# Two-layer attention kernel: the work and loads ahead of the first batch put in another order, the second weight product taken from split weights

## The diff under test

The first loads come in pieces: wk1 and wq1 in four chunks of rows each, x of batch 0 in four. M1 is summed with the chunk as the outer loop, over four PSUM halves. Of batch 0, the norm, q, k and V now stand ahead of M2. ScalarE makes the high parts of the layer 0 weights. wv1 and wp1 are loaded later and split, and M2 is made by three fp32r products behind the scores of slot 0, into `ops` and `tps`. wp0 is loaded behind the eight stores of the split wq0 and wk0. The main loop is unchanged, but for a wait for M2's low parts ahead of its first transposes.

```diff
 sync:
-            load(wk1_raw, wk1, M1)
-            load(wq1_raw, wq1, M1)
+            for k in range(KT):
+                for dst, w in ((wk1_raw, wk1), (wq1_raw, wq1)):
+                    sp.dma_start(dst[:, k, :], w[k * P:(k + 1) * P, :]).then_inc(m_chunk[k], 16)
...
-            sp.dma_start(xin[:], x[0]).then_inc(x_in, 16)
+            for k in range(KT):
+                sp.dma_start(xin[:, k, :], x[0, :, k, :]).then_inc(x0_in[k], 16)
             load(raw[WQ0], wq0, WQ0)
             load(raw[WK0], wk0, WK0)
-            load(raw[WP0], wp0, WP0)
-            load(wv1_raw, wv1, M2)
-            load(wp1_raw, wp1, M2)
             load(raw[WV0], wv0, WV0)
...
+            store_qk(WK0)
+            store_qk(WQ0)
+            load(raw[WP0], wp0, WP0)
+            sp.wait_ge(w_lo[M1], KT - 2)
+            for i in range(2):
+                sp.wait_ge(s_free[i], 1)
+            store_whole(M1, M1_D, m1_out)
+            sp.wait_ge(wqk_in, 32)
+            sp.wait_ge(qk_out[WK0], QK_OUT)
+            load(wv1_raw, wv1, WV1)
+            load(wp1_raw, wp1, WP1)
+            sp.wait_ge(wv_in, 16)
+            store_whole(WV0, WV_D, w_out)
 tensor:
-            product(wk1_raw, wq1_raw)
...
+            for k in range(KT):
+                pe.wait_ge(m_chunk[k], 32)
+                for c in range(KT):
+                    last = mm(m1_dst[c], wk1_raw[:, k, c * P:(c + 1) * P], wq1_raw[:, k, :],
+                              start=k == 0, stop=k == KT - 1)
...
             by_vector(tps[0][:, 0:KT], wq1_raw, BK1)
             by_vector(tps[0][:, KT:2 * KT], wk1_raw, BQ1)
...
+            pe.wait_ge(wqk_in, 32)
+            channel_units([pro_unit(0), pro_unit(1)], wqk, (P, 0),
+                          [(n, k, k + 1 if n == 0 else None) for k in range(KT) for n in range(2)])
             pe.wait_ge(w_in[WP0], 16)
             by_vector(tps[1][:, 0:KT], raw[WP0], BV0).then_inc(p_mm, 1)
-            pe.wait_ge(w_in[M2], 32)
-            pe.wait_ge(w_lo[M1], KT)
-            product(wv1_raw, wp1_raw)
-            pe.wait_ge(p_vec, 7)
-            by_vector(tps[0][:, 0:KT], wp1_raw, BV1).then_inc(p_mm, 1)
-            pe.wait_ge(p_vec, 8)
-            pe.wait_ge(wqk_in, 32)
-            channel_unit(pro_unit(0), wqk, P, 0)
-            channel_unit(pro_unit(1), wqk, 0)
             pe.wait_ge(wv_in, 16)
             v_units([pro_unit(2 + n) for n in range(MT // 2)], wbig[0])
+            pe.wait_ge(w_in[WP1], 16)
+            pe.wait_ge(p_vec, 6)
+            by_vector(tps[0][:, 0:KT], wp1_raw, BV1).then_inc(p_mm, 1)
             scores0(0, 0)
+            pe.wait_ge(p_vec, 8)
...
+            for n in (WV1, WP1):
+                pe.wait_ge(w_lo[n], KT)
+            for c in range(KT):
+                split_mm(m2_dst[c], [[part_of(WV1, a, k)[:, c * P:(c + 1) * P] for a in range(2)] for k in range(KT)],
+                         [[part_of(WP1, l, k) for l in range(2)] for k in range(KT)]).then_inc(p_mm, 1)
             for b in range(B):
...
                         scores0(b, d + 1)
+                    if b == 0 and d == 0:
+                        pe.wait_ge(w_lo[M2], KT)
                     transposes(b * T_BATCH + 2 * d, att(b, 2 * d), 2 * d)
 scalar:
+            weight_hi(WQ0)
+            weight_hi(WK0)
...
+            weight_hi(WP0)
+            next_v_out(pro_unit(2), 0)
+            act.wait_ge(m1_out, 16)
+            weight_hi(WV1)
+            next_v_out(pro_unit(3), 1)
+            weight_hi(WP1)
```

More of the change, by code:

```diff
@@ L189, in attention_blocks @@
         w1_raw = at("w1_raw", [P, KT, 2 * C], KT * N)
+        wk_place = at("wk_place", [P, 2 * KT * C], KT * N, F32R)
         wv_place = at("wv_place", [P, 2 * KT * C], 2 * KT * N, F32R)
+        w0_raw = at("w0_raw", [P, 2, KT, C], 2 * KT * N)
         p_odd = at("p_odd", [P, MT, HALF], 2 * KT * N)
         xn = at("xn", [P, 2, KT, N], 3 * KT * N, F32R)
-        w_raw = at("w_raw", [P, 4, KT, C], 3 * KT * N)
+        w_raw = at("w_raw", [P, 2, KT, C], 3 * KT * N)
         xa = at("xa", [P, KT, N], 3 * KT * N)
@@ L293, in attention_blocks @@
         c_in = sem("c_in")
[L295 to L299, removed]
+        WQ0, WK0, WV0, WP0, WV1, WP1, M1, M2 = range(8)
+        w_in = [sem(f"{n}_in") for n in ("wq0", "wk0", "wv0", "wp0", "wv1", "wp1")]
+        w_hi = [sem(f"{n}_hi") for n in ("wq0", "wk0", "wv0", "wp0", "wv1", "wp1", "m1", "m2")]
+        w_lo = [sem(f"{n}_lo") for n in ("wq0", "wk0", "wv0", "wp0", "wv1", "wp1", "m1", "m2")]
+        m_chunk = [sem(f"wk1_wq1_in{k}") for k in range(KT)]
+        x0_in = [sem(f"x0_in{k}") for k in range(KT)]
+        qk_out = [sem("wq0_out"), sem("wk0_out")]
+        m1_out = sem("m1_out")
         w_out = sem("w_out")
@@ L400, in attention_blocks, with part_of @@
         wv1_raw, wp1_raw = halves(w1_raw[:])
[L401 to L405, removed]
+        raw = {WQ0: w_raw[:, 0], WK0: w_raw[:, 1], WV0: w0_raw[:, 0], WP0: w0_raw[:, 1], WV1: wv1_raw, WP1: wp1_raw}
+        kq_late = split_place(kq[:, 4:8, :].rearrange("p a n -> p (a n)"))
+        lo_place = split_place(wv_place[:])
+        split = {WQ0: kq_late, WK0: split_place(wk_place[:]), WV0: wbig[0], M1: wbig[1], WP0: kq_late,
                  M2: split_place(y[:].bitcast(F32R).rearrange("p k n -> p (k n)"))}
         scales = {WQ0: SCALE0, M1: SCALE1}
-        QK_OUT, W_OUT = 2 * 16 * PAIRS, 16 * (PAIRS + 2)
+        m1_dst = [sps[c // 2][:, c % 2 * HALF:(c % 2 + 1) * HALF] for c in range(KT)]
+        m2_dst = [ops[0][:], ops[1][:], tps[0][:], tps[1][:]]
+        QK_OUT, W_OUT = 16 * PAIRS, 16 * (PAIRS + 1)
+        def part_of(n, l, k):
+            if n in (WV1, WP1):
+                return (wbig[1], lo_place)[l][:, n - WV1, k, :]
+            return split[n][:, l, k, :]
         @block.sync
@@ L413, in load @@
                 sp.dma_start(dst, w.rearrange("(k p) n -> p k n", p=P)).then_inc(w_in[n], 16)
-            load(wk1_raw, wk1, M1)
-            load(wq1_raw, wq1, M1)
-            for dst, a in ((vec, vectors), (idn, ident), (gm, gmean)):
+            for k in range(KT):
+                for dst, w in ((wk1_raw, wk1), (wq1_raw, wq1)):
+                    sp.dma_start(dst[:, k, :], w[k * P:(k + 1) * P, :]).then_inc(m_chunk[k], 16)
+            for dst, a in ((vec, vectors), (gm, gmean), (idn, ident)):
@@ L418, in _, with blocks_of @@
                 sp.dma_start(dst[:], a).then_inc(c_in, 16)
-            sp.dma_start(xin[:], x[0]).then_inc(x_in, 16)
+            for k in range(KT):
+                sp.dma_start(xin[:, k, :], x[0, :, k, :]).then_inc(x0_in[k], 16)
             load(raw[WQ0], wq0, WQ0)
             load(raw[WK0], wk0, WK0)
-            load(raw[WP0], wp0, WP0)
-            load(wv1_raw, wv1, M2)
-            load(wp1_raw, wp1, M2)
             load(raw[WV0], wv0, WV0)
+            def blocks_of(n):
+                return split[n].bitcast(F32).rearrange("p l k n -> p (l k) n")
@@ L427, in _, with columns_of @@
+            def columns_of(n):
+                return slice((n == WK0) * P, (n == WK0) * P + P)
             for n in (WQ0, WK0):
                 sp.wait_ge(w_lo[n], KT)
[L429 to L432, removed]
+                sp.dma_start(wqk[:].bitcast(F32).rearrange("p l k n -> p (l k) n")[:, :, columns_of(n)],
+                             blocks_of(n)[:, :, 0:P]).then_inc(wqk_in, 16)
@@ L433, in _, with store_qk @@
+            def store_qk(n):
                 for p in range(PAIRS):
                     dst = WQK_D[p].rearrange("p (a n) -> p a n", a=2 * KT)
-                    sp.dma_start(dst[:, :, cols], src[:, :, p * P:(p + 1) * P]).then_inc(qk_out, 16)
+                    sp.dma_start(dst[:, :, columns_of(n)], blocks_of(n)[:, :, p * P:(p + 1) * P]).then_inc(qk_out[n], 16)
             def store_whole(n, dst, sem):
                 sp.dma_start(dst, split[n].bitcast(F32).rearrange("p l k n -> p (l k n)")).then_inc(sem, 16)
-            sp.wait_ge(w_lo[M1], KT)
@@ L441, in _ @@
-            store_whole(M1, M1_D, w_out)
+            store_qk(WK0)
[11 more added lines that the diff above has]
+            store_whole(WV0, WV_D, w_out)
@@ L442, in _ @@
+            sp.wait_ge(qk_out[WQ0], QK_OUT)
+            sp.wait_ge(s_ready[1], 1)
+            sp.dma_start(wqkf, WQK_D[1]).then_inc(wqk_in, 16)
             sp.wait_ge(w_lo[WP0], KT)
@@ L447, in _ @@
                 sp.dma_start(WP_D[p].rearrange("p (l n) -> p l n", l=2), src[:, :, p, :]).then_inc(w_out, 16)
[L448 to L452, removed]
+            sp.wait_ge(w_lo[M2], KT)
             store_whole(M2, M2_D, y_out)
-            sp.wait_ge(qk_out, QK_OUT)
+            sp.wait_ge(m1_out, 16)
             def inverse_out(c, slot):
@@ L492, in store @@
                 sp.dma_start(out[b, :, c, cols], y[:, c, cols]).then_inc(y_out, 16)
-            next_first(pro_unit(1))
             sp.wait_ge(w_out, W_OUT)
@@ L577, in by_vector @@
                 return ins
[L579 to L584, removed]
             def s_take(unit):
@@ L739, in last_projection @@
```

(108 more changed lines are left out.)

## The program it belongs to

```python
# layer 0: 8 heads of 64 channels
xn  = group_norm(x)                              # 32 groups
q, k, v = split(einsum('bchw,oc->bohw', xn, w_qkv) + b_qkv)
attn = softmax(q^T k * 64**-0.5)
x = x + einsum('bchw,oc->bohw', v @ attn^T, w_proj) + b_proj
# layer 1: one head of 512 channels
hn  = group_norm(x)
q, k, v = conv1x1(hn, q_w), conv1x1(hn, k_w), conv1x1(hn, v_w)   # each + bias
attn = softmax(q^T k * 512**-0.5)
x = x + conv1x1(v @ attn^T, proj_w) + proj_b
```

## Baseline

| | us |
|---|---|
| median of 3 runs | 3306.98 (3306.93 to 3309.79) |
| the profiled execution, own time | 3307.47 |
| its span in the profile | 3305.3 |
| TensorE busy in the span | 3260.2 (99%) |
| VectorE, ScalarE, GpSimd busy | 1889.9, 1330.7, 586.9 |
| first matmul starts | 8.96 |
| first transposes of the main loop | 105.75 |

### Profiler output for the unedited kernel

The page is one execution under the profiler, slowest core; times in us unless marked ns, Lnnn a source line. Parts: engine busy times, 40 slices in busy tenths (PEclk is TensorE's granted clock), DMA queues, the critical chain, the costliest instruction groups (busy, mean ns, idle before and its releaser), DMA issues.

```text
span 3305.3 us, 49240 instructions
## 1 busy us (share of the span) xinstructions
PE 3260.2 (99%) x20136; PEld 2540.4 (77%) x20136; DVE 1889.9 (57%) x2752; ACT 1330.7 (40%) x2251; POOL 586.9 (18%) x651
## 2 busy tenths in 40 slices
PE   8999999999999999999999999999999999999989
PEld 6777887778877788777887778777787778877768
DVE  4466446664466635666356653566536674466643
ACT  1455225552255522554235532455224562245521
POOL 0134002240022300223002320023101340012300
PEclk8999999999999999999999999999999999999989
DMA  9122112131122212223022130221302212121110
GB/s 336 41 59 81 74 52 83 56 113 39 67 74 74 87 42 93 52 71 122 7 96 68 58 112 13 90 71 58 109 19 100 65 52 105 45 77 39 27 51 32
DMA packets 87469, 240.60 MB, mean 73 GB/s; under 512 B 26832, under 2 KB 37328, under 8 KB 77008
## 3 DMA queue, kind: packets, MB, share of 16 engines
q1 hardware_dynamic: 87248, 237.46, 21.9%
HBM read 205.68 MB, written 29.66 MB: 71 GB/s over the span
## 4 chain that ended last, share of the span: by engine, by line
PE 93%; issue 3%; DVE 1%; ACT 1%; DMA 1%; POOL 0%; POOLq 0%; SPq 0%; DVEq 0%; ACTq 0%
PE ops L596 22%; PE tps L684 15%; PE sps L640 14%; PE ops L698 14%; PE sps L672 12%; PE sps L596 8%; PE tps L596 3%; PE sps L610 2%; PE sps L737 1%; PE sps L582 1%; DVE pt L1169 1%; PE tps L575 1%; DMA wv_place<-wv_split 1%; ACT p_even L915 0%; ACT pr L907 0%
## 5 line engine op out<-in xcount | busy, mean ns | idle before, releaser
L1153 DVE TENSOR_REDUCE nmax<-sps 128x1 f32<-128x1024 f32 x512 | 603.1, 1220 | 404.6 <-PE sps L672 395.1
L907 ACT ACTIVATE pr<-sps,nmax 128x1024 f32<-128x1024 f32 x576 | 639.2, 1118 | 339.1 <-DVE nmax L1360 298.2
L684 PEld LDWEIGHTS tps<-idn,pr 128*128 128x128 f32 x4608 | 516.1, 141 | 153.4 <-issue 114.8
L684 PE MATMUL tps<-idn,pr 128*128 128x128 f32 x4608 | 613.9, 276 | 13.9 <-ACT p_even L915 8.2
L1432 POOL TENSOR_TENSOR ob<-osum,rb 64x256 fp32r<-64x256 f32 x240 | 205.3, 856 | 2312.6 <-ACT osum L931 2303.6
L672 PE MATMUL sps<-kq 64*128 64x512 f32 x3072 | 425.1, 408 | 5.0 <-ACT pr L907 3.8
L672 PEld LDWEIGHTS sps<-kq 64*128 64x128 f32 x3072 | 270.3, 184 | 140.0 <-issue 95.3
L596 PE MATMUL sps<-kq,xn 128*128 128x512 f32 x1536 | 362.7, 393 | 0.0
L596 PEld LDWEIGHTS sps<-kq,xn 128*128 128x128 f32 x1536 | 284.8, 188 | 57.3
L596 PE MATMUL ops<-xn,wqk 128*128 128x512 f32 x1152 | 296.6, 402 | 0.0
L596 PE MATMUL ops<-pt,v 128*128 128x256 f32 (+1 forms) x1536 | 271.3, 337 | 0.0
(11 more groups left out here) (126 smaller groups left out, 3590.6 us busy)
## 6 DMA issues: line engine op xcount, KB each, us to landing
rb<-inverse_sums SPq DMA_DIRECT2D x144, 256.0 KB, 3.8
pt<-m_split SPq DMA_DIRECT2D x16, 2048.0 KB, 7.8
wqk<-wqk_split SPq DMA_DIRECT2D x31, 1024.0 KB, 4.8
y<-in_x SPq DMA_DIRECT2D x8, 2048.0 KB, 7.9
out_x<-y SPq DMA_DIRECT2D x64, 256.0 KB, 2.1
wp<-wp_split SPq DMA_DIRECT2D x30, 512.0 KB, 4.6
trow<-in_x SPq DMA_DIRECT2D x28, 512.0 KB, 4.0
xa<-in_x SPq DMA_DIRECT2D x7, 2048.0 KB, 7.8
```

The source lines that it names most:

```text
L684: last = nc.tensor.transpose(tps[h][:, j * P:(j + 1) * P], pr[:, i % 2, (4 * h + j) * P:(4 * h + j + 1) * P], idn[:])
L907: nc.scalar.activation(pr[:, i % 2, :], sps[unit[0]][:], ACT.Exp, bias=nmax[:, i % 4:i % 4 + 1], accum_out=rsum[:, i // GRP % 2, col:col + ...
L1153: op.tensor_reduce(out=nmax[:, i % 4:i % 4 + 1], in_=src[:], axis=AX.X, op=ALU.max, negate=True).then_inc(maxed, 1)
```

## Forecast, written ahead of the run

TensorE, busy 99% of the span, was taken to bound the kernel. Gains of 4.5, 4.3 and 4.9 us, together 13.7, less 4.7 given back, left 9 us net and a forecast of 3298 us, 8 in 10 between 3292 and 3304.

## Measured

Change in run time: -0.4%.

| | before | changed |
|---|---|---|
| time, median of 6 runs, us | 3310.06 (3306.93 to 3312.89) | 3295.39 (3293.24 to 3296.47) |
| the profiled execution, own time / span, us | 3307.47 / 3305.3 | 3296.34 / 3294.1 |
| first matmul starts, us | 8.96 | 4.13 |
| first transposes of the main loop, us | 105.75 | 96.25 |
| first row of attention times V, us | 121.93 | 111.20 |

The ratio is 0.996, with a 95% interval from 0.995 to 0.9971. Between the two profiles the span is 11.2 us shorter.

What follows compares the result with a forecast made beforehand.

Steps and rivals of the forecast that it cites:

- TensorE sets the end, and only the time of the first transposes can move it: Whole kernel: TensorE is busy 99% of the span, the main loop keeps its work; first transposes from 105.75 to near 97 us.
- M1 earlier by 4.5 us: Kernel start: with a quarter of wk1 and wq1 enough to begin, M1 starts near 4.5 us, not 8.9; 4.5 us gained.
- M2 from 15.83 to about 11.5 us: Weight product M2 ahead of the main loop: 48 of the cheaper matmuls take about 11.5 us, not 15.83; 4.3 us gained.
- M2 fills 4.9 us of waiting: Between the scores of slot 0 and the transposes: M2 fills 4.9 us in which row maxima and exponentials run.
- 4.7 us given back, mostly as a wait of about 4 us for the weights wp0: Before the last bias vector and V: wp0 arrives near 49 us, TensorE about 4 us ahead; with slower clock, 4.7 us lost.
- The other side: Start of kernel: strided stores hold the queue 20 us or more, loads come late, TensorE idles 18 us: 3311 us; slower, 0.09.

## Afterwards

### Why the prediction was right, and which of its steps missed

The main cause of the gain is that TensorE's path to the main loop became 9.5 us shorter, and the first slot behind it (from its transposes to its first row of attention times V) 1.2 us, by three parts: the weight product M1 starts with a quarter of its weights, the weight product M2 is made from split weights, and M2 runs while the first row maxima and exponentials are made. With all three undone and the new order of norm, q, k and V kept, the kernel took 3308.33 us, a ratio of 0.9998 [0.9988, 1.0007] to the kernel before, against 3295.39 us and 0.996 [0.995, 0.9971] with the change. With M1 alone held until all its weights were in it took 3300.21 us, with M2 alone from unsplit fp32 weights 3298.55, and with M2 alone put ahead of the scores 3301.28. These are 4.82, 3.16 and 5.89 us above the changed kernel, 13.87 together, and all three at once are 12.94.

- **TensorE sets the end, and only the time of the first transposes can move it.** Largely right. They were said for about 97 us and came at 96.25, from 105.75. But the lead grew by another 1.23 us in the first slot, which took 14.95 us at a clock of 1.00 in place of 16.18 at 0.92. This is the step that failed: the prediction counted the wait before the slot, and not the slower clock behind it. With M2 put back ahead of the scores, wait and slow slot both came back: 4.39 us at the transposes, 5.68 at the first row of attention times V. In the three profiles with the wait (the kernel before, M2 put ahead, all three undone) the slot took 16.18, 16.24 and 16.49 us; in the three without it (the change, M1 held, M2 from fp32) 14.95, 14.96 and 14.95. The Trainium skill, in "TensorE: Matmul & The Clock Gate", section Terms, puts the loss in throttled time at that time times the share of clock missing. By that rule, as an estimate, a mean of 0.92 between full and half clock is 2.6 of the 16.18 us at half and a loss of 1.3 us; the trace agrees, with 1.23 us.
- **M1 earlier by 4.5 us.** Right: 4.83 us (8.96 to 4.13). With M1 held until all its weights were in, 5.62 us later in that run, the transposes came 4.01 us later.
- **M2 from 15.83 to about 11.5 us.** Missed a little: 12.26 us, as its first 4.14 us ran at 0.71 of the clock. At full clock it is 10.88 us against 13.93 for the fp32 product. That is 0.227 us for a matmul from split parts and 0.871 us for an fp32 one, so three of the first cost 0.68 us against 0.87. The Trainium skill, "FP8 and Floating Point Precision", section TensorE Precision Notes, says that true fp32 goes through the array in four passes; the trace is near it, with 3.84 times the time of one matmul from split parts. In place of 3.3 us, expected of a slow start, the fp32 M2 alone cost 1.57 us at the transposes, as in that run the clock was whole. With all three parts undone it began slow and took 15.57 us, 3.3 us above 12.26.
- **M2 fills 4.9 us of waiting.** Right for 3.8 of them: the wait for exponentials is gone. The rest belongs to a wait of 1.2 us for V's last eviction ahead of the scores, which the forecast counted as row maxima and exponentials. It is gone too, but the last bias vector, now between V and the scores, fills it, not M2: with M2 put ahead of the scores only the 3.8 us came back.
- **4.7 us given back, mostly as a wait of about 4 us for the weights wp0.** The size was right, in part by luck. In the profile of the changed kernel TensorE did not wait for wp0. It gave back 3.5 us in q, k and V (38.06 against 34.58 us) and 1.0 us in M1 (16.87 against 15.86), 4.5 together. q and k ran at 0.79 of the clock and ended at 48.36 us, not near 45, and by then wp0 was in. But two of the undone kernels (M2 from fp32, M2 put ahead) run the same instructions up to the last bias vector, and in their profiles q and k ended at 46.6 and 44.6 us and TensorE waited 1.85 and 2.57 us for wp0. V ended at 77.25 and 76.05 us there and at 76.96 in the changed kernel. So in one execution it was the clock, in others clock and wait together, and no wait for wp0 in any of the profiles was over 2.57 us. That wp0 came near the forecast 49 us was luck: its load was issued at 37.61 us, as the eight stores ahead began at 24.51 us, not near 28, and held the queue for 13.0 us, not 20.4 (twice the 10.19 us of four stores before the change). The forecast left out the load's own time, which was 10.19 and 9.42 us in the two kernels just named. The slow bias vectors cost nothing new: 11.57 + 4.38 + 3.47 us against 9.10 + 6.83 + 3.48.
- **The other side, weights arriving late one after another, at 3311 us.** It did not happen; TensorE's only wait in the first 110 us was the 4.1 us for the first chunk.

The time, 3295.39 us, lies 2.6 us below the forecast 3298. About 1.2 us is the first slot's clock. The rest is not traced to a cause: the kernel before had medians of 3306.98, 3310.06 and 3307.6 us over 3, 6 and 24 runs, so a miss of this size is within what its median moved by.

### What to carry to other kernels

Where one engine fills 99% of the span, its few waits at the start are worth listing one by one: work that depends on nothing nearby, here a weight product, can be put into a wait for other engines, and the gain here was the wait of 3.8 us plus the 1.2 us of clock that came behind it. To know what a reorder of many lines is worth, undo its parts singly and together: three edits of a few lines gave back all of it, and the large reorder by itself gained nothing. Up to a point where kernels run the same instructions, compare their traces: here they differed by 1.2 us, and a part smaller than that is not read from one trace.

### What the runs showed of the hardware

TensorE's clock fell here while the profile called it fully busy. Matmuls with one column each (L601 and L776 of the changed kernel) were busy for 11.56 of 11.56 us and 1.60 of 1.60 us, while the granted clock was 0.59 and 0.50. It had been 1.00 in M1 just before (12 to 21 us), and q and k behind them began slow (0.79).

At the start, the clock column of a stretch can't be trusted alone. From 4.13 to 12 us of the changed kernel it read 1.00, but its weight loads stood 0.85 us apart at first and 0.43 us apart later, as at half and at full clock; the fp32 M2, at a clock of 1.00, took 0.435 us for each of 32 (start us, us, engine line, operation; in brackets the idle time before):

```profile
7.71 0.34 PEld L763 LDWEIGHTS sps<-y 128*128 128x128 f32 x1 [0.52 <-issue]
8.56 0.34 PEld L763 LDWEIGHTS sps<-y 128*128 128x128 f32 x1 [0.52 <-issue]
...
10.01 0.19 PEld L763 LDWEIGHTS sps<-y 128*128 128x128 f32 x1 [0.26 <-issue]
10.44 0.19 PEld L763 LDWEIGHTS sps<-y 128*128 128x128 f32 x1 [0.24 <-issue]
```
